# Q and K of a windowed attention in two partition groups, with score products issued in pairs of banks

## What was changed

Heads 0 to 7 lie on partitions 0 to 49 and heads 8 to 15 on 64 to 113 of Q and K, which have half the columns. The copies that spread the parts are each two of half the size. Row scores are computed by `row_pair`, key scores by `key_pair`: both masks, then the products of the two head groups in turn, one to each bank, with one semaphore step for both. A pair starts once both banks are free. In `experts` four pairs stand where eight banks stood, at other places; VectorE takes its maxima at the same places as before, in the new order of heads.

```diff
@@ COUNT
-         "v_ps": 1, "v_sb": 1, "s_ps": 8, "rowmax": 8, "maxT_ps": 1, "max_hi": 1, "max_lo": 1,
-         "st_ps": 8, "probs": 8, "pv_ps": NB, "rden": 2, "o_div": 2, "op_ps": 1, "x1": 1, "x1_kept": 1,
+         "v_ps": 1, "v_sb": 1, "s_ps": 4, "rowmax": 8, "maxT_ps": 1, "max_hi": 1, "max_lo": 1,
+         "st_ps": 4, "probs": 8, "pv_ps": NB, "rden": 2, "o_div": 2, "op_ps": 1, "x1": 1, "x1_kept": 1,
@@ tensors
-        Q = sb("Q", [ROWS + 2, H0, S], BF16)
-        K = sb("K", [ROWS + 2, H0, WIN + S], BF16)
+        Q = sb("Q", [HALF + ROWS + 2, HH, S], BF16)
+        K = sb("K", [HALF + ROWS + 2, HH, WIN + S], BF16)
@@ spread_queries (spread_keys alike)
-                    eng.dma_start(Q[2 * D0 * w:2 * D0 * w + 2 * D0, :, :],
-                                  qd[D0 * slot:D0 * slot + 2 * D0, :, :]).then_inc(sem["qk_rows"], 16)
+                    for half in range(2):
+                        at = HALF * half + 2 * D0 * w
+                        eng.dma_start(Q[at:at + 2 * D0, :, :],
+                                      qd[D0 * slot:D0 * slot + 2 * D0, HH * half:HH * half + HH, :])\
+                            .then_inc(sem["qk_rows"], 16)
@@ spread_max
-                    sp.dma_start(Q[ROWS + part:ROWS + part + 1, :, :], nhl[:, part, :]).then_inc(sem["max_rows"], 16)
+                    sp.dma_start(Q[ROWS + part:HALF + ROWS + part + 1:HALF, :, :], nhl[:, part, :])\
+                        .then_inc(sem["max_rows"], 16)
@@ exps (ScalarE)
-                    have(act, "st_ps", b, k)
+                    have(act, "st_ps", b, n)
@@ TensorE
-            def row_scores(b, first, last):
...
+            def row_pair(b, pair):
+
+                t, j4 = pair // 2, pair % 2
+                lower, upper = A[1], A[0]
+                if pair == 0:
                     have(pe, "qk_rows", b)
+                    have(pe, "qk_sb", b)
+                    have(pe, "probs", b - 1)
+                    have(pe, "v_sb", b)
+                else:
+                    have(pe, "rowmax", b, 2 * pair - 2)
+                for bank in (lower, upper):
+                    if pair and bank is upper:
+                        have(pe, "rowmax", b, 2 * pair - 1)
                     pe.matmul(bank[:, 0:HG * KT], identb[:, :], mask_s[:, t:t + 1, :].broadcast_to([P, HG, KT]),
                               start=True, stop=False, skip_group_check=True)
+                for h in range(HG):
+                    for j in range(P // QT):
+                        q0 = P * t + QT * j
+                        for half, bank in ((0, lower), (1, upper)):
+                            r0 = HALF * half
                             tile = pe.matmul(bank[QT * j:QT * j + QT, KT * h:KT * h + KT],
-                                             Q[0:ROWS, HG * hg + h, q0:q0 + QT], K[0:ROWS, HG * hg + h, q0:q0 + KT],
+                                             Q[r0:r0 + ROWS, HG * j4 + h, q0:q0 + QT],
+                                             K[r0:r0 + ROWS, HG * j4 + h, q0:q0 + KT],
                                              start=False, stop=(h == HG - 1), skip_group_check=True)
-                    tile.then_inc(sem["s_ps"], 1)
+                tile.then_inc(sem["s_ps"], 1)
...
+            def key_pair(b, n):
+
+                if n == 0:
                     have(pe, "max_rows", b)
                     have(pe, "max_lo", b)
+                for half in range(2):
+                    if n:
+                        have(pe, "probs", b, 2 * n - 2 + half)
+                    pe.matmul(A[half][:, :], identb[:, :], mask_t[:, min(n, 1):min(n, 1) + 1, :].broadcast_to([P, HH, WIN]),
+                              start=True, stop=False, skip_group_check=True)
+                for h in range(HH):
+                    for half in range(2):
+                        rows = slice(HALF * half, HALF * half + ROWS + 2)
+                        last = pe.matmul(A[half][:, WIN * h:WIN * h + WIN], K[rows, h, WIN * n:WIN * n + KEYS],
+                                         Q[rows, h, WIN * n:WIN * n + WIN], start=False, stop=(h == HH - 1),
+                                         skip_group_check=True)
                 last.then_inc(sem["st_ps"], 1)
@@ experts (scores(i) is row_pair(rows, i), before row_scores(rows, i, i + 1))
                 scores(0)
                 gate_up(b, 2)
+                gate_up(b, 3)
+                gate_up(b, 4)
                 scores(1)
-                gate_up(b, 3)
-                scores(2)
-                gate_up(b, 4)
-                scores(3)
                 turn_weights(b)
                 gate_up(b, 5)
                 combine(b, 0)
                 combine(b, 1)
-                scores(4)
                 gate_up(b, 6)
                 down(b, 0)
+                scores(2)
                 combine(b, 2)
-                scores(5)
                 down(b, 1)
                 gate_up(b, 7)
                 down(b, 2)
                 combine(b, 3)
                 down(b, 3)
-                scores(6)
                 gate_up(b, 8)
+                scores(3)
                 down(b, 4)
-                scores(7)
                 down(b, 5)
                 down(b, 6)
                 if rows is not None:
                     max_rows(rows)
@@ VectorE
             def row_max(b, k):
-                t, hg = k // 4, k % 4
-                have(dve, "s_ps", b, k)
+                t, hg = k // 4, 2 * (k % 2) + (k // 2) % 2
+                have(dve, "s_ps", b, k // 2)
```

More of the change, by code:

```diff
@@ L38 @@
 ROWS = 2 * D0 * WINDOWS
+HALF = 64
+HH = H0 // 2
 HC = 4
@@ L59 @@
           "gk", "gb", "mg", "mu", "md"]
-COUNT = {"x_in": 16, "ctxT_in": 16, "ctx_in": 16, "qk_kept": 16 * 2 * (PARTS - 1), "low_kept": 32, "qk_rows": 16 * 2 * WINDOWS, "max_rows": 32, "out_st": 16,
+COUNT = {"x_in": 16, "ctxT_in": 16, "ctx_in": 16, "qk_kept": 16 * 2 * (PARTS - 1), "low_kept": 32, "qk_rows": 16 * 2 * 2 * WINDOWS, "max_rows": 32, "out_st": 16,
          "xres": 1, "xnT_ps": 1, "xnT_sb": 1, "qk_ps": 1, "qk_sb": 4, "split_r": 1, "split_mid": 1, "parts": 1,
-         "v_ps": 1, "v_sb": 1, "s_ps": 8, "rowmax": 8, "maxT_ps": 1, "max_hi": 1, "max_lo": 1,
-         "st_ps": 8, "probs": 8, "pv_ps": NB, "rden": 2, "o_div": 2, "op_ps": 1, "x1": 1, "x1_kept": 1,
+         "v_ps": 1, "v_sb": 1, "s_ps": 4, "rowmax": 8, "maxT_ps": 1, "max_hi": 1, "max_lo": 1,
+         "st_ps": 4, "probs": 8, "pv_ps": NB, "rden": 2, "o_div": 2, "op_ps": 1, "x1": 1, "x1_kept": 1,
          "q1_max": 1, "q1_clip": 1, "q1_rec": 1, "q1_s": 1, "q1_inv": 1, "q1_big": 2, "q1_int": 1, "q1T_ps": 1, "q1b_ps": 1,
@@ L265, in spread_keys @@
                 if K_FROM[w] == slot:
-                    eng.dma_start(K[2 * D0 * w:2 * D0 * w + 2 * D0, :, :],
-                                  kd[D0 * slot:D0 * slot + 2 * D0, :, :]).then_inc(sem["qk_rows"], 16)
+                    for half in range(2):
+                        at = HALF * half + 2 * D0 * w
+                        eng.dma_start(K[at:at + 2 * D0, :, :],
+                                      kd[D0 * slot:D0 * slot + 2 * D0, HH * half:HH * half + HH, :])\
+                            .then_inc(sem["qk_rows"], 16)
         def wait_made(eng, sem_, steps, name):
@@ L300, in keep_pad @@
                 wait_made(sp, s_fill, FILLS, "K_empty")
-                sp.dma_start(kd[:, :, 0:WIN], K[0:PARTS * D0, :, 0:WIN]).then_inc(s_pad, 16)
+                for half in range(2):
+                    sp.dma_start(kd[:, HH * half:HH * half + HH, 0:WIN], K[0:PARTS * D0, :, 0:WIN]).then_inc(s_pad, 16)
             def keep(b, part):
@@ L654, in _ @@
             wait_made(act, s_fill, FILLS, "pad")
-            zeros = ctxT[32:ROWS + 2, None, None, 0:WIN].broadcast_to([ROWS + 2 - 32, H0, NB, WIN])
-            nc.scalar.activation(K[32:ROWS + 2, :, WIN:].rearrange("p h (n s) -> p h n s", s=WIN), zeros, ACT.Copy, bias=1.0)\
-                .then_inc(s_ones, 1)
+            for at in (32, HALF + 32):
+                end = at - 32 + ROWS + 2
+                zeros = ctxT[at:end, None, None, 0:WIN].broadcast_to([end - at, HH, NB, WIN])
+                nc.scalar.activation(K[at:end, :, WIN:].rearrange("p h (n s) -> p h n s", s=WIN), zeros, ACT.Copy, bias=1.0)\
+                    .then_inc(s_ones, 1)
             act.wait_ge(loaded["l0"], N_L0)
@@ L738, in _ @@
             setup(2, 4)
-            act.wait_ge(s_pad, 16)
-            act.wait_ge(s_ones, 1)
+            act.wait_ge(s_pad, 32)
+            act.wait_ge(s_ones, 2)
             have(act, "qk_kept", 0)
@@ L787, in qk_proj @@
                 have(pe, "xnT_sb", b)
+                have(pe, "ctxT_in", b)
                 bank = proj_bank(b)
@@ L790, in qk_proj @@
                 pe.matmul(bank[:, S:2 * S], wk, ctxT[:, WIN:], start=True, stop=True).then_inc(sem["qk_ps"], 1)
-            def row_scores(b, first, last):
-                if first == 0:
+            def row_pair(b, pair):
+                t, j4 = pair // 2, pair % 2
+                lower, upper = A[1], A[0]
```

(66 more changed lines are left out.)

## What the kernel has to compute

```python
def ctx(x):                       # blocks of 64 and the block before each
    xb = x.reshape(Bq, H, nb, Bk, D)
    prev = jnp.concatenate([jnp.zeros_like(xb[:, :, :1]), xb[:, :, :-1]], axis=2)
    return jnp.concatenate([prev, xb], axis=3)
scores = jnp.einsum('bhnrd,bhncd->bhnrc', qb, kc)
band = (c >= r) & (c <= r + Bk)
scores = jnp.where(valid[None, None], scores.astype(jnp.float32), neg_inf)
attn = jax.nn.softmax(scores, axis=-1).astype(q.dtype)
out = jnp.einsum('bhnrc,bhncd->bhnrd', attn, vc)
...
x = x + _L0_xattn_ref(_layernorm(x), ctx_1024, ctx_1024, ...)
x = x + _L0_ffn_ref(_layernorm(x), ...)      # ternary weights, conv, silu
x = x + _L1_xattn_ref(_layernorm(x), ctx_1024, ctx_1024, ...)   # linear attention
x = x + _L1_ffn_ref(_layernorm(x), ...)      # 16 experts, 4 taken, and a shared one
```

## Baseline

| what | value |
|---|---|
| median of 3 runs | 433.12 us (432.58 to 433.74) |
| profiled execution, own time | 433.93 us |
| span in its trace | 432.2 us |
| TensorE matmul busy | 372.0 us (86%) |
| TensorE weight load busy | 285.3 us (66%) |
| VectorE busy | 300.2 us (69%) |
| ScalarE busy | 200.2 us (46%) |
| GpSimd busy | 115.6 us (27%) |
| chain that ended last | PE 43%, DVE 20%, issue 20%, POOL 7% |
| row scores, 1024 products (L811) | 23.4 us busy, 212 ns each |
| key scores, 512 products (L834) | 26.6 us busy, 194 ns each |
| row maxima, 64 reductions (L1296) | 35.4 us busy, 554 ns each |
| TensorE's longest waits by line | L894 for DVE 11.7 us in 8 times; L972 for DVE 7.8 us in 8 times |

### One profiled run, no edit

How to read it: one execution, slowest core, us unless ns; L and a number is a source line. 1 busy time by engine, 2 the same in 40 slices (tenths; PEclk the granted TensorE clock), 3 DMA queues, 4 the chain that set the end, 5 groups by cost and what they waited for, 6 DMA issues and landing times.

```text
span 432.2 us, 14295 instructions
## 1 busy us (share of the span) xinstructions
PE 372.0 (86%) x5508; PEld 285.3 (66%) x5508; DVE 300.2 (69%) x1031; ACT 200.2 (46%) x402; POOL 115.6 (27%) x185
## 2 busy tenths in 40 slices
PE   0967998798999999999999999999999988793497
PEld 0834686476777667766777686768676866592376
DVE  4843474968867787768777877688778676756451
ACT  4514411653474447543664357434843554353124
POOL 3532011422503250233223232315221502050205
PEclk9986799999999999999999999999999999987669
DMA  7433264061005200430024101510070000000000
GB/s 255 102 55 101 93 121 169 14 109 38 3 22 103 51 3 14 88 58 9 14 67 52 36 14 36 82 36 6 25 112 1 0 17 2 3 13 0 2 0 13
DMA packets 20527, 20.95 MB, mean 48 GB/s; under 512 B 3852, under 2 KB 18444, under 8 KB 19724
## 3 DMA queue, kind: packets, MB, share of 16 engines
q1 hardware_dynamic: 19820, 17.89, 19.0%
q10 hardware_dynamic: 672, 2.59, 2.0%
HBM read 16.09 MB, written 4.24 MB: 47 GB/s over the span
## 4 chain that ended last, share of the span: by engine, by line
PE 43%; DVE 20%; issue 20%; POOL 7%; DMA 4%; ACT 4%; DVEq 2%; SPq 1%; POOLq 0%; ACTq 0%
PE F L1021 7%; PE A L834 4%; PE A L831 4%; POOL l_rs_s L445 3%; PE M L853 3%; DVE l_xn_s L1271 3%; PE O L853 2%; PE M L989 2%; PE A L811 2%; DMA Q<-nhl 2%; PE M L990 2%; PE F L989 2%; PE F L894 2%; DMA bo_s<-in_bo 2%; PE A L806 2%
## 5 line engine op out<-in xcount | busy, mean ns | idle before, releaser
L476 POOL TENSOR_TENSOR inter<-inter,cbs 128x256 f32<-128x256 f32 x64 | 45.1, 734 | 81.5 <-ACT cbs L632 80.7
L557 ACT ACTIVATE PT<-A 128x512 f32<-128x512 f32 x64 | 36.9, 595 | 16.6 <-PE A L834 16.2
L1296 DVE TENSOR_REDUCE mx<-A 128x4 f32<-128x384 f32 x64 | 35.4, 554 | 11.9 <-PE A L811 11.5
L1021 PE MATMUL F<-md_s,inter 128*128 128x128 f32 x288 | 42.4, 282 | 0.5 <-POOL inter L476 0.5
L1021 PEld LDWEIGHTS F<-md_s,inter 128*128 128x128 f32 x288 | 37.7, 191 | 4.7 <-POOL inter L476 2.4
L442 POOL TENSOR_TENSOR l_ve_s<-l_mv_s,eps 128x2 f32<-128x2 f32 x32 | 6.3, 197 | 126.1 <-DVE l_mv_s L1266 126.1
L1271 DVE TENSOR_SCALAR l_xn_s<-x_s,l_mv_s,l_rs_s 128x128 f32<-128x128 f32 x64 | 27.5, 472 | 13.9 <-POOL l_rs_s L445 13.9
L625 ACT ACTIVATE ga<-M 128x256 f32<-128x256 f32 x48 | 18.4, 384 | 38.0 <-PE M L990 38.0
L989 PE MATMUL M<-x4T,mg_s 128*128 128x256 f32 x96 | 33.0, 427 | 0.0
L456 POOL TENSOR_TENSOR rem<-qk,parts_s 128x512 f32<-128x512 f32 x8 | 9.2, 1156 | 81.7 <-ACT qk L543 81.7
L834 PEld LDWEIGHTS A<-Q,K 50*128 50x128 bf16 x512 | 18.9, 96 | 17.2 <-issue 17.2
(11 more groups left out here) (250 smaller groups left out, 877.4 us busy)
## 6 DMA issues: line engine op xcount, KB each, us to landing
K<-kd SPq DMA_DIRECT2D x21, 160.0 KB, 4.4
Q<-qd SPq DMA_DIRECT2D x24, 128.0 KB, 5.2
qd<-parts_s SPq DMA_DIRECT2D x24, 64.0 KB, 1.5
kd<-parts_s SPq DMA_DIRECT2D x24, 64.0 KB, 1.6
x_s<-in_x SPq DMA_DIRECT2D x8, 128.0 KB, 2.1
ctxT_s<-in_ctxT SPq DMA_DIRECT2D x8, 128.0 KB, 2.1
ctxn<-in_ctx SPq DMA_DIRECT2D x8, 128.0 KB, 2.2
ctx_all<-in_ctxT SPq DMA_DIRECT2D x1, 1024.0 KB, 7.3
```

The lines of the kernel that those rows point to most:

```text
L476: pool.tensor_tensor(inter[:, c, :], inter[:, c, :], cbs[:, c % 4, :], ALU.mult)\
L557: nc.scalar.activation(PT[:, n % 2, 8 * (k % 2):8 * (k % 2) + 8, :].rearrange("p h q -> p (h q)"), A[k % 2][:, :], ACT.Exp).then_inc(sem[" ...
L1021: last = pe.matmul(Y[:, P * t:P * t + P], inter[:, c, P * t:P * t + P], md[:, c, :], start=(c == 0 and t == 0), stop=(c == MC - 1), skip_g ...
L1296: v.tensor_reduce(mx[:, HG * hg:HG * hg + HG, t], A[(k + 1) % 2][:, 0:HG * KT] .rearrange("p (h c) -> p h c", c=KT), AX.X, ALU.max).then_i ...
```

## Forecast, written ahead of the run

TensorE was taken to run its order nearly without a gap, with VectorE ending last in a few stretches. Six iterations at +1.4, seven at -0.4 and +1 to +2 at the start gave +7.4 us: 440.5 us, 433 to 446.

## Measured

The kernel now needs 1.7% more time.

| what | before | after |
|---|---|---|
| median | 433.43 us (4 runs, 432.58 to 438.54) | 441.12 us (4 runs, 439.81 to 442.75) |
| ratio | | 1.0171, 95% interval 1.0131 to 1.0210 |
| profiled execution, own time / span | 433.93 / 432.2 us | 439.81 / 437.7 us |
| TensorE matmul busy | 372.0 us | 354.8 us |

A forecast was written before the change was run, and what follows sets the result against it.

The forecast's parts named there:

- VectorE stands 1.1 us ahead of maximum 4: Expert part: row pair 2 now follows down(0), is ready near 248.3 us, and VectorE waits 1.1 us for it.
- The last maximum moves back 1.5 us, and the transpose behind it holds up TensorE: End of the row maxima: the last, started at 253.32 us before, moves about 1.5 us back; TensorE's transpose needs it.
- the coupling of pair 3 with its maxima: Expert part: row pair 3 waits for maximum 5 and maximum 6 for pair 3, some 0.5 us more.
- Six iterations at +1.4 us from the row pairs: Steady loop: each of six iterations with rows to score grows by 1.4 us, as VectorE's maxima come later.
- A key pair saves 0.4 of 1.34 us, a row pair 0.25 of 0.88: TensorE's score products: two row groups at once and masks back to back save 0.4 us per key pair, 0.25 per row pair.
- The savings of key pairs 0 and 1 turn into wait: Before the turn of the FFN rows, where TensorE already waits 0.98 us on VectorE: their saving becomes wait.
- About 0.4 us per iteration remains from key pair 2, seven times -0.4: Steady loop: only key pair 2's saving reaches the end, about 0.4 us in each of seven iterations with key scores.
- +1 to +2 us at the start: Start of the kernel, where pairs alternate with their maxima: 1 to 2 us are added.

## Review

### Why the prediction of a slower kernel was right, and where a step of it missed

The prediction was 440.5 us (433 to 446) for a measured median of 441.12. The main cause is the place of row pair 2 in TensorE's order: behind down(0), which waits for GpSimd, while VectorE has nothing to do ahead of maximum 4 but wait. With the pair moved up ahead of gate_up(6) and down(0), all else as in the change, the kernel took 434.02 us beside 434.02 for the kernel before (ratio 0.9983, where the change has 1.0171), and the stretch from the routing to VectorE's copy of the turned maxima fell from 18.93 to 17.71 us (17.67 before) in the iterations at full clock.

- **VectorE stands 1.1 us ahead of maximum 4.** Right: 1.11 us in the trace.
- **The last maximum moves back 1.5 us, and the transpose behind it holds up TensorE.** Right in sum: 1.51 us, and 1.26 us of it reach the copy. It was put together from 1.1 for pair 2 and 0.5 for the coupling of pair 3 with its maxima. With pair 2 moved up, the coupling alone delayed the last maximum by 0.30 us and the copy by 0.04.
- **Six iterations at +1.4 us from the row pairs, 8.4 in all.** Near: 7.7 us in all in the traces. Three iterations have 1.17 to 1.26 us, two have 2.12 and 1.67, where the clock fell (last section), and the last has 0.27. With the row pairs at their new places and key scores bank by bank the kernel took 442.69 us; with the key pairs and single row banks at their old places it took 431.95.
- **A key pair saves 0.4 of 1.34 us, a row pair 0.25 of 0.88.** Key pairs: two banks took 1.30 us from the first mask to what follows, a pair takes 0.87. Row pairs save less: 0.33 and 0.41 us in the chain, 0.14 less than 0.88.
- **The savings of key pairs 0 and 1 turn into wait.** Right, and too mild: TensorE's wait ahead of its transposes of the FFN rows rose from 0.98 to 1.55 us, and the stretch from the copy of the maxima to the second silu product grew by 0.32 us. All products of pair 1 wait for both exponentials of pair 0, so ScalarE starts on pair 1 7.03 us behind the copy of the maxima instead of 6.67 (with key pairs and single row banks, against before). In its order the two exponentials of pair 1 stand ahead of the second tanh, which those transposes need. With that tanh ahead of them a kernel with key pairs and single row banks took 427.67 us; with the old order it took 431.95, in another comparison, where the kernel before was 0.9 us faster.
- **About 0.4 us per iteration remains from key pair 2, seven times -0.4.** This is the step that failed. TensorE went on behind pair 2 0.44 us sooner, counted from the second silu product (2.61 against 3.05 us). But VectorE's two products of the FFN rows with their scales then ran beside GpSimd's last split of Q and K and took 1.73 instead of 1.28 us:

```profile
223.61 1.28 DVE L1398 TENSOR_TENSOR th_s<-hc,q2b 128x512 f32<-128x512 f32 x2
```

```profile
223.92 1.16 POOL L470 TENSOR_TENSOR parts_s<-rem,parts_s 128x512 bf16<-128x512 f32 x1 [1.74 <-ACT parts_s L559]
224.50 1.73 DVE L1402 TENSOR_TENSOR th_s<-hc,q2b 128x512 f32<-128x512 f32 x2
```

The first row is of the kernel before, the other two are of the change. With the split made to wait, in the kernel with key pairs and single row banks, the products took 1.28 us again, and the rounding behind them was slowed instead, from 0.75 to 1.72 us. Of key pair 3 about 0.2 us came through, which the prediction had left out. Key pairs without row pairs leave an iteration at 44.90 us against 44.81 before: no gain, where -0.4 was put down.

- **+1 to +2 us at the start.** Not borne out: the traced execution was 4.2 us ahead there. The start differs by some us from trace to trace (the second copy of maxima lies between 68.8 and 73.0 us in those of all kernels tried), so what of it belongs to the change stays open.

The prediction's terms add up to +6.6 to +7.6 us, of which it took 7.4; the medians lie 7.7 us apart. That is better than the terms: the traced executions have +7.7 from the row pairs, +1.1 where the key pairs were to give -2.4 in the same six iterations, -4.2 at the start and +0.9 behind the last iteration, 5.5 us between the spans in all. The gain of the key pairs that did not come and the loss at the start that did not come are of opposite sign, and that they nearly cancel is luck. The mechanism that makes the kernel slower was right.

The Trainium skill, "TensorEngine Tiling (Array Packing)", section Performance Considerations, says that tiling speeds up TensorE but not the emptying of PSUM, which may then become the limit. The trace agrees in part: TensorE's busy time fell by 17.2 us, the reductions that empty the row scores stayed at 552 ns each (554 before), and TensorE's waits for them ahead of the masks of the row pairs rose from 3.1 to 12.4 us. But it was not their speed that made the kernel slower, as moving pair 2 alone gave the time back.

The section Tiling Modes of the same page of the Trainium skill says that a change of tiling mode drains TensorE. The traces neither show nor exclude it: ahead of the first weight load of the key products the weight loads stood 17.2 us in 64 times before (0.27 each) and 12.9 us in 32 times after (0.40 each), put down to "issue", while the products themselves show no gap.

### What to carry to other kernels

When two steps that an engine emptied one by one are joined, ask first which engine reads the result in its own fixed order, and what that engine does if the joined step comes where the second of the two stood: here it mattered for one pair of four, and that pair's place ahead of or behind two steps of TensorE was worth 1.6% (434.02 against 441.12 us). A saving on the busiest engine is a gain only in the stretches where that engine ends last; cut the loop by rows of another engine and read each stretch by itself. On the consumer's engine, try letting the work that another chain waits for go ahead of work that nobody needs yet: the tanh ahead of two exponentials took 0.77 us off an iteration of 44.90 us.

### What the runs showed of the hardware

**Two row groups at once.** Sixteen key products over two groups of 50 partitions took 0.41 us from the first to the last, as eight in one group did before (0.40 us). After, and then before:

```profile
213.77 0.60 PE L845 MATMUL A<-mask_t,identb 128*128 128x512 bf16 x2
214.30 0.41 PE L850 MATMUL A<-Q,K 50*128 50x64 bf16 x16
214.64 0.71 PE L962 MATMUL M<-Z_s,Wq_s 128*128 128x128 f32 x4
```

```profile
215.63 0.38 PE L831 MATMUL A<-mask_t,identb 128*128 128x512 bf16 x1
...
216.59 0.40 PE L834 MATMUL A<-Q,K 50*128 50x64 bf16 x8
216.93 0.65 PE L853 MATMUL O<-PT,V 128*32 128x64 f32 x32
```

**VectorE and GpSimd slow each other.** Beside a GpSimd subtraction a VectorE product of two SBUF operands took up to 1136 ns instead of 684, and an fp32 to bf16 rounding of one SBUF operand up to 1382 ns instead of 421; the subtraction itself took 1.27 us instead of 1.16. The two products took longer the more of the first of them lay beside the subtraction: 1.28 us with 0.09 us beside it (the kernel before), 1.42 with 0.28 (the tanh moved ahead), 1.73 with 0.58 (the change). So it is the meeting with GpSimd that costs, and not the data. The Trainium skill, "VectorE: DVE Perf Modes", section Two Vector instructions with no wait between them, has VectorE's second SBUF read interface shared with GpSimd. The traces fit that, but no run here separates the interface from other causes.

**The clock fell behind a pause, in some iterations.** Windows of the change, first in an iteration where the clock fell and then at the same place in the next. The columns are the window and its length, the busy time of TensorE, its weight loads, VectorE, ScalarE and GpSimd with their instructions, the granted clock, the DMA share and GB/s:

```profile
148.00:152.00 4.00, 2.62 (x44) 1.56 (x43) 3.73 (x23) 0.84 (x3) 0.00 (x0) 1.00 0.01 2
152.00:156.00 4.00, 4.00 (x16) 3.00 (x15) 2.34 (x9) 1.74 (x4) 1.15 (x2) 0.57 0.00 0
194.90:198.90 4.00, 2.62 (x44) 1.53 (x43) 3.69 (x22) 1.02 (x3) 0.00 (x0) 1.00 0.00 0
198.90:202.90 4.00, 3.51 (x41) 2.49 (x48) 2.51 (x9) 1.74 (x4) 1.85 (x3) 1.00 0.00 0
```

In the change TensorE is busy 2.62 us of four, as it waits 1.1 us for a maximum ahead of the second mask of row pair 1, and in the first case the granted clock is 0.57 on average in the next four, so near the lower level of 1.2 GHz for most of them. That iteration's stretch from the routing to the copy of the maxima takes 19.80 us instead of 18.92. In the next iteration the same pause is followed by a full clock. All six iterations of the change have the pause (2.61 to 2.71 us busy of four), and the clock fell behind two of them; with the row pairs but without key pairs it fell behind one of six, and with pair 2 moved up behind one of six. The five kernels with single row banks are busy 3.35 to 3.47 us of four at that place, and in their 30 iterations the clock never fell there. So the pause goes with the falls but does not bring one each time, and what else it takes is not shown. The waits that a change brings can thus cost a second time, in an iteration here and there.
